# A gated state as two products, one of them ahead of the tanh, and two codes moved behind it

### What is the reference?

```python
def gru_cell(x, h, w_ih, w_hh, b_ih, b_hh):
    ir, iz, inn = jnp.split(x @ w_ih.T + b_ih, 3, axis=1)
    hr, hz, hn = jnp.split(h @ w_hh.T + b_hh, 3, axis=1)
    r = jax.nn.sigmoid(ir + hr)
    z = jax.nn.sigmoid(iz + hz)
    n = jnp.tanh(inn + r * hn)
    return (1.0 - z) * n + z * h
...
x = x + d_edge[:, None] * edge_output + d_node[:, None] * node_output
...
h = jnp.maximum(_layernorm(x, axis=-1), 0.0)
rank = jnp.cumsum(adj != 0, axis=1)
deg = rank[:, -1:]
k = jnp.minimum(deg, 100.0)
pos = rank - (deg - k)
w = mask * jnp.where(pos > 0, 0.5 ** (k - pos), 0.0)
x = x + w @ (h @ weight) + bias
```

### What was edited?

In units 0 and 1 ScalarE writes 1 - z into `r` behind the gates, VectorE multiplies z with the old state ahead of its wait for the tanh, and a product and a sum follow the tanh; in the other units the state stays difference, product, sum. `code(3)` moves from ahead of the first state to behind the candidates of unit 1, and `code(5)` from ahead of the second state to behind it; `code(1)` moves behind the first state.

```diff
+        SPLIT_GATE = (0, 1)
...
                 if u:
 
-                    act.wait_ge(gru_v, (u - 1) * GV + 4)
+                    act.wait_ge(gru_v, (u - 1) * GV + (5 if u - 1 in SPLIT_GATE else 4))
                 act.activation(r, A_r, ACT.Sigmoid, bias=cell_b[:, 0:1]).then_inc(gru_a, 1)
                 act.activation(z, A_z, ACT.Sigmoid, bias=cell_b[:, 1:2]).then_inc(gru_a, 1)
+
+            def other_gate(u):
+
+                act.wait_ge(gru_a, u * GA + 2)
+                act.wait_ge(gru_v, u * GV + 1)
+                act.activation(r, z, ACT.Identity, bias=ones_f[:, :], scale=-1.0).then_inc(rest_gate, 1)
...
             make_room(6)
             make_room(7)
+            other_gate(0)
             candidates(0)
             turn_out(1)
             weigh(0)
...
             weigh(2)
+            other_gate(1)
             candidates(1)
             weigh(4)
             weigh(5)
...
+            def old_share(u):
+
+                b, k = divmod(u, 2)
+                dve.wait_ge(rest_gate, u + 1)
+                if k == 0:
+                    dve.wait_ge(states_loaded[b % 2], 64 * (b // 2 + 1))
+                dve.tensor_tensor(z, z, HD[b % 2][:, :, k * W2:(k + 1) * W2], ALU.mult).then_inc(gru_v, 1)
+
+            def new_share(u):
+
+                dve.wait_ge(gru_a, u * GA + 3)
+                dve.wait_ge(gru_v, u * GV + 3)
+                dve.tensor_tensor(nn, r, nn, ALU.mult).then_inc(gru_v, 1)
+                dve.wait_ge(gru_v, u * GV + 4)
+                dve.tensor_tensor(dd, nn, z, ALU.add).then_inc(gru_v, 1)
...
             candidates(0)
+            old_share(0)
             dve.wait_ge(room_ready, NCH)
+            new_share(0)
             code(1)
-            code(3)
-            states(0)
             mix(3)
             mix(1)
             new_rows(0)
             first_rows(0)
             mix(2)
             candidates(1)
+            code(3)
             weigh(3)
+            old_share(1)
+            new_share(1)
             code(5)
-            states(1)
             code(7)
             code(9)
```

More of the change, by code:

```diff
@@ L145, in fast_layers @@
         exps = stat[:, 0:2, :]
-        names = """score_rows score_rows_out last_marked last_stripped first_piece first_var first_h both_step diag_loaded w_loaded cell_w_loaded bias_loaded consts bias_step
+        names = """rest_gate score_rows score_rows_out last_marked last_stripped first_piece first_var first_h both_step diag_loaded w_loaded cell_w_loaded bias_loaded consts bias_step
             room_clear prep rstd_step h_ready own_step small_w small_w_out signs_kept
@@ L153, in fast_layers @@
             first_norm first_normed""".split()
-        (score_rows, score_rows_out, last_marked, last_stripped, first_piece, first_var, first_h, both_step, diag_loaded, w_loaded, cell_w_loaded, bias_loaded, consts, bias_step, room_clear, prep,
+        (rest_gate, score_rows, score_rows_out, last_marked, last_stripped, first_piece, first_var, first_h, both_step, diag_loaded, w_loaded, cell_w_loaded, bias_loaded, consts, bias_step, room_clear, prep,
          rstd_step, h_ready, own_step, small_w, small_w_out, signs_kept, masks_used, tiles_used, staged, moved,
```

### What did one profiled run look like?

The page is one execution under the profiler, slowest core; times in us unless marked ns, Lnnn a source line. Parts: engine busy times, 40 slices in busy tenths (PEclk is TensorE's granted clock), DMA queues, the critical chain, the costliest instruction groups (busy, mean ns, idle before and its releaser), DMA issues.

```text
span 340.6 us, 7223 instructions
## 1 busy us (share of the span) xinstructions
PE 329.5 (97%) x2685; PEld 176.4 (52%) x2688; DVE 264.4 (78%) x626; ACT 257.5 (76%) x257; POOL 148.5 (44%) x248
## 2 busy tenths in 40 slices
PE   7999999999999999999999989989999999999994
PEld 5454455554455544455544545754555545555554
DVE  4568676777766777767777877998999999999924
ACT  3768685877677757577675687899898999989900
POOL 5222252143233224323323100147796577978870
PEclk9999999999999999999999998999999999999999
DMA  7999999999999999999999402220020000000003
GB/s 257 408 405 415 403 366 359 392 373 348 345 341 347 365 349 349 338 350 349 359 349 347 168 2 62 64 55 9 2 64 2 0 2 3 0 3 2 0 4 130
DMA packets 14664, 72.27 MB, mean 212 GB/s; under 512 B 3040, under 2 KB 4896, under 8 KB 6560
## 3 DMA queue, kind: packets, MB, share of 16 engines
q1 hardware_dynamic: 14384, 71.69, 57.6%
q10 hardware_dynamic: 240, 0.07, 0.1%
HBM read 68.60 MB, written 1.05 MB: 204 GB/s over the span
## 4 chain that ended last, share of the span: by engine, by line
PE 80%; DVE 10%; ACT 3%; issue 2%; POOL 2%; DMA 1%; SPq 0%; ACTq 0%
PE ps L950 80%; DVE signs L759 2%; DMA tiles<-in_adj 1%; DVE signs L754 1%; ACT signs L435 1%; DVE r_t L816 1%; DVE r_t L814 1%; ACT counts L455 1%; DVE tiles L798 1%; DVE h L769 1%; DVE nn_t L828 0%; DVE moments L837 0%; DVE nn_t L804 0%; DVE r_t L818 0%; DVE signs L601 0%
## 5 line engine op out<-in xcount | busy, mean ns | idle before, releaser
L435 ACT ACTIVATE signs<-tiles 128x2048 fp8e4<-128x2048 f32 x64 | 121.8, 1904 | 45.8 <-DVE tiles L690 38.1
L950 PE MATMUL ps<-tiles,h 128*64 128x512 f32 x512 | 123.7, 598 | 0.7 <-DVE tiles L690 0.7
L950 PEld LDWEIGHTS ps<-tiles,h 128*64 128x64 f32 x512 | 42.9, 138 | 43.5 <-issue 34.5
L950 PE MATMUL ps<-signs,rest_f 128*64 128x512 fp8e4 (+1 forms) x364 | 60.6, 379 | 0.0
L950 PE MATMUL ps<-signs,low_b 128*64 128x512 fp8e4 (+1 forms) x364 | 60.6, 379 | 0.0
L348 POOL TENSOR_TENSOR rest_f<-h 128x64 f32<-128x64 f32 x32 | 17.5, 548 | 98.7 <-PE ps L950 86.8
L586 DVE TENSOR_SCALAR signs<-signs 128x1024 uint16<-128x1024 uint16 x61 | 25.9, 425 | 35.3 <-PE ps L950 35.3
L601 DVE TENSOR_TENSOR signs<-room_t,signs 128x1024 uint16<-128x1024 uint16 x61 | 44.2, 724 | 0.1
L950 PE MATMUL ps<-signs,h 128*64 128x512 fp8e4 x256 | 40.1, 379 | 0.8 <-ACT signs L435 0.5
L488 ACT ACTIVATE signs<-signs,flag_off 128x2048 int16<-128x2048 uint8 x20 | 39.4, 1993 | 1.5 <-PE ps L950 1.4
L950 PEld LDWEIGHTS ps<-signs,h 128*64 128x64 bf16 x256 | 17.8, 110 | 35.2 <-issue 33.6
(11 more groups left out here) (151 smaller groups left out, 494.1 us busy)
## 6 DMA issues: line engine op xcount, KB each, us to landing
tiles<-in_adj SPq DMA_DIRECT2D x63, 1024.0 KB, 5.1
tiles<-tiles SPq DMA_DIRECT2D x16, 128.0 KB, 2.4
tiles<-in_adj SPq DMA_DIRECT2D x2, 512.0 KB, 4.5
xs<-in_x SPq DMA_DIRECT2D x4, 192.0 KB, 8.0
out<-xs SPq DMA_DIRECT2D x3, 256.0 KB, 2.8
out<-xs SPq DMA_DIRECT2D x2, 128.0 KB, 2.7
xs<-in_x SPq DMA_DIRECT2D x2, 64.0 KB, 4.7
xs<-in_x SPq DMA_DIRECT2D x1, 128.0 KB, 9.4
```

What stands on the lines that cost most here:

```text
L435: act.activation(signs[:, it * (2 * N) + u * TW:it * (2 * N) + (u + 1) * TW].bitcast(FP8), tiles[:, u * TW:(u + 1) * TW], ACT.Sign, accum_ ...
L950: return pe.matmul(dst, lhsT, rhs, start=start, stop=stop, skip_group_check=True)
```

### How fast was the old version?

| | before |
|---|---|
| time, median of 3 runs | 341.47 us (341.32 to 342.81) |
| the profiled execution's own time | 342.5 us |
| its span | 340.6 us |
| TensorE busy | 329.5 us (97%) |
| VectorE busy | 264.4 us (78%) |
| ScalarE busy | 257.5 us (76%) |
| GpSimd busy | 148.5 us (44%) |
| chain that ended last, by engine | PE 80%, DVE 10%, ACT 3%, issue 2%, POOL 2%, DMA 1% |

### Did it help?

New time over old: 1.0053, so slower.

| | before | after |
|---|---|---|
| time, median of 20 runs each | 342.21 us (340.98 to 344.14) | 344.40 us (342.68 to 345.93) |
| ratio to before, 95% interval | | 1.0053 (1.0035 to 1.0072) |
| the profiled execution's own time | 342.5 us | 344.26 us |
| its span | 340.6 us | 342.1 us |

The account below looks back on a forecast made before the run. The prediction took the tensor engine as the limit before and after, with the vector engine's order setting when it gets states and weights. Its terms, -0.07 + 0.65 + about 0.1 = +0.7 us, gave 342.2 us, range 340.7 to 343.6.

Parts of the forecast that it names:

- Almost nothing is won in the first unit: First unit: the new gate delays the tanh, VectorE waits, and the rows begin near 218.17 instead of 218.24 us, -0.07.
- the prediction's way to a faster kernel: First unit: the gate fits without delaying the tanh, the code's whole 0.65 us is won, later lags vanish in slack; 340.8 us.
- The second unit's state ends where it did: Second unit: one code is traded for the other ahead of the state, which still ends near 227.9 us.
- The weighing of half 5 has to wait until about 228.6 and the gates of the third unit come some 2.1 later: ScalarE's second of three weighings, begun near 226.45 us before, waits for the displaced code; third unit's gates come 2.1 us later.
- Most of this has slack; about 0.1 is left of it: Weights are made ahead, so of the late weighing and gates only about 0.1 us reaches TensorE's wait at 272.92 us.
- The code ahead of the new rows costs 0.65, seen in full at the normalisation: Second unit: the displaced code delays the new rows by 0.65 us, all seen where TensorE awaits the normalisation at 237.54 us.
- The sum of +0.7 us: Whole kernel: -0.07 from the first unit, 0.65 at the normalisation and about 0.1 at the later wait, giving 342.2 us.

### Why was the prediction right in its direction and wrong in its size?

The main cause of the loss is one moved instruction, by way of another engine's list. The code of half 5 was put behind the second unit's state, ScalarE's list has the weighing of half 5 right behind that of half 4, and ScalarE stood still 1.96 us for it. The gates of the third unit then came 2.61 us later and its state 2.69 later, and TensorE, which had not waited for that state before, waited 1.46. Two runs show it from both sides: the moved codes alone, without the split state, gave the same wait of 1.46 and a ratio of 1.0032 (1.0014 to 1.0050); and the whole change with ScalarE weighing another half, 8, in the gap lost the wait and fell from 1.0053 to 1.0014 (0.9996 to 1.0033). A third run shows that moving this code back does not mend the change: with it ahead of the second state again the stall and the wait of 1.46 went, but the ratio was 1.0021 (1.0007 to 1.0035). The code of half 3, moved out of the first unit, then came on top of it, and TensorE waited 1.24 for the second state, not 0.63, and 0.64 for the normalisation of the second unit.

- "Almost nothing is won in the first unit": right. The prediction said that the new activation takes the tanh's slot and that VectorE waits for it. It waited 0.79, 0.61 more than before. Net of the 0.25 us by which this execution ran late ahead of the change, the tanh began 0.60 later, the new rows 0.03 and the first decayed product 0.01. So the prediction's way to a faster kernel, a gate that fits without delaying the tanh, did not come about. The split state with all codes at their old places took 1.0004 (0.9987 to 1.0022) of the time before: neither gain nor cost.
- "The second unit's state ends where it did": right. TensorE turned it at 228.37 after 228.02, with 0.25 of the 0.35 from ahead of the change.
- "The weighing of half 5 has to wait until about 228.6 and the gates of the third unit come some 2.1 later": right in its mechanism and a little small. The weighing began at 228.95 and the gates came 2.61 later, 2.36 without the common 0.25. The Trainium skill, Trainium Architecture — The Big Picture, section Inside one NeuronCore, says that each engine has its own instruction stream and that the engines meet only through semaphores. The trace agrees: VectorE had run the codes of halves 6 and 8 by 211.70, yet ScalarE stood 1.96 us at the weighing of half 5.
- "Most of this has slack; about 0.1 is left of it": this is the step that failed. It looked at the slack of the weights, which are made well ahead, and not at that of the third state, which hangs on the same gates. That slack was in the rows of before: the state ended at 238.83 and was used at 240.25, 1.42 us. A lag of 2.69 against it leaves 1.27, and TensorE came 1.32 later to it, 1.07 net of the common start. Up to TensorE's products with the hidden weights for the sixth unit, 0.29 more was lost, 0.23 of it in the wait there, 1.37 instead of 1.14. That is 1.36 in all, where the prediction put this step at 0.1.
- "The code ahead of the new rows costs 0.65, seen in full at the normalisation": the delay came, but TensorE did not see it in this kernel. The new rows began 0.63 later, net of the common start (230.04 after 229.16), yet GpSimd ended the normalisation at 236.96 instead of 237.49, as it took 4.9 us and not 6.3, and TensorE came to it at 237.36 with no wait. With 6.3 us TensorE would have come to the third state at about 241.1, an estimate (232.05 + 6.31 + 0.05 from there to TensorE's start + 2.71 from 237.54 to 240.25), which is ahead of that state's 241.52: the stall hides this cost either way, and the two were added as if they were apart. In the run with half 8 weighed in the gap the cost came out: TensorE waited 0.76 for the normalisation instead of 0.36 and was 0.49 late behind it, 0.10 of that from the second state.
- The sum of +0.7 us stands against +1.36 between the two traces, from the first sigmoid to these products of the sixth unit, and 1.8 us by the ratio. The time, 344.40 us, lies above the range, which ended at 343.6; 0.74 of the 2.2 us from the forecast of 342.2 is in the time before, 341.47 from three runs and 342.21 from twenty. That the kernel got slower was forecast, in part by luck: the term that carried the sum, 0.65, gave no wait, and the one put at 0.1 made the loss.

### What carries over to other kernels?

A producer moved behind other work delays every later item of its consumer's list, since that list is worked off in order: ask which of these items has the least slack, and not only the item that the producer feeds. Slack is the time from a result's end to its first use, and lag is how much later a change makes it end. Lag less slack gave the delay of TensorE at the third state to 0.05 us here (1.27 against 1.32). Where the late input can't be had earlier, another item of the consumer's list can go into the gap: that won back 0.87 of 1.36 us here, at no extra work.

### What did the runs show of the hardware?

GpSimd's normalisation of the second unit took 6.3 us before (231.18 to 237.49) and 4.9 in the change (232.05 to 236.96), with the same instructions on the same data sizes. In the timeline of before GpSimd's product takes 1.14 and its difference 0.73, beside VectorE's codes, additions with both operands in SBUF, the on-chip memory of the engines:

```profile
234.40 1.22 DVE L759 TENSOR_TENSOR signs<-room_t,signs 128x2048 uint16<-128x2048 uint16 x1
234.73 1.14 POOL L393 TENSOR_TENSOR h_f<-h_f,rs_t 128x128 f32<-128x128 f32 x1
235.53 0.89 DVE L754 TENSOR_TENSOR signs<-room_t,signs 128x1024 uint16<-128x1024 uint16 x1
235.95 0.73 POOL L396 TENSOR_TENSOR rest_f<-h_f 128x128 f32<-128x128 f32 x1
```

In the timeline of the change VectorE stands still up to 235.62 and then runs the two candidate operations of the third unit, which take one of their two 128x512 operands (`ps`) from PSUM, the memory of TensorE's results. Beside them the same two take 0.40 each:

```profile
235.61 0.40 POOL L394 TENSOR_TENSOR h_f<-h_f,rs_t 128x128 f32<-128x128 f32 x1
235.62 0.75 DVE L813 SCALAR_TENSOR_TENSOR nn_t<-ps,cell_b,r_t 128x512 f32<-128x512 f32 x1 [2.52 <-ACT r_t L503]
236.09 0.40 POOL L397 TENSOR_TENSOR rest_f<-h_f 128x128 f32<-128x128 f32 x1
236.41 0.69 DVE L816 TENSOR_TENSOR nn_t<-nn_t,ps 128x512 f32<-128x512 f32 x1
```

In the run with half 8 weighed in the gap VectorE ran a code beside the product again (234.93 to 236.17), and the product took 1.01. The Trainium skill, SBUF — State Buffer, section Who interferes with whom, says that a VectorE instruction with two inputs in SBUF contends with a GpSimd instruction that reads SBUF. The trace agrees: before, GpSimd's product ends at 235.87, 0.25 behind VectorE's first addition (235.62), and its difference at 236.68, 0.26 behind the second (236.42); in the run with half 8 in the gap the product ends at 236.43, 0.26 behind the addition there. In the change both took 0.40 while VectorE was at work with an operand from PSUM. So it was not only whether VectorE worked, but what it ran beside GpSimd, that set GpSimd's time here. The stall put the candidates there in place of the codes, and with the shorter normalisation its later start gave no wait in the change.
